# Blanking expert regions early, reading two groups' registers at once, and sixteen gather buffers

## The diff under test

The tails are no longer written. Instead the first 128 rows of every region are blanked when attention begins, by four transfers of 16 regions each, and GpSimd's first scatter waits for them. A tile that would run past its expert's end is moved back, so that it ends with the expert's last row (or covers the blanked first rows of a short expert). The rows that a moved tile reads again are masked: in them the number that stands for the tile's expert is raised by a multiple of 64, so that no row matches. This adds a wide table (`again_b`) and four more transposing matrix products, with a third bank of PSUM, and about a dozen VectorE steps to `plan`. Some of its temporaries now lie in buffers of the experts. SyncE reads the registers of two groups at a time, ahead of all waits of the first of the two, and for group 0 ahead of the wait for the last scatter. `combine` has a buffer for each of its 16 fetches; fetch t is issued when fetch t - 8 has landed, sums are formed in place in `hT`, and stores are issued after all fetches.

```diff
@@ plan
+        dve.wait_ge(made, 7)
+        step(nc.vector.tensor_scalar(at_half[:, :], at_row[:, :], float(HP * NE), -float(HP * NE),
+                                     ALU.is_ge, ALU.mult))
+        step(nc.vector.tensor_tensor(at_half[:, :], at_half[:, :], at_row[:, :], ALU.add))
+        for last, width in ((last_s, P), (last_h, HP)):
+            nc.vector.scalar_tensor_tensor(out=last[:, :], in0=base[:, :], scalar=-float(width), in1=region[:, :],
+                                           op0=ALU.add, op1=ALU.max).then_inc(lasted, 1)
...
+        step(nc.vector.tensor_tensor(li[:, :], tr[:, :], li[:, :], ALU.min))
+        step(nc.vector.tensor_tensor(again[:, :], tr[:, :], li[:, :], ALU.subtract))
+        step(nc.vector.tensor_scalar(again_b[:, :, :], again[:, :].unsqueeze(2).to_broadcast([P, HB, P]), float(NE),
+                                     None, ALU.mult))
+        nc.vector.tensor_tensor(tr[:, :], li[:, :], valid[:, :], ALU.mult).then_inc(cols, 1)
...
+        pe.wait_ge(*psP3_free)
+        for h in range(HB):
+            nc.tensor.matmul(psP3[:, h * P:(h + 1) * P], again_b[:, h, :], ident[:, :], start=True, stop=True)
...
-    def clear_tails(eng, engine, first):
-
-        eng.wait_ge(tails_ok, 1)
-        eng.wait_ge(made, 6)
-        with eng.Fori(0, NE // 2 // 4) as t:
-            rows = nc.values_load_multi_w_load_instructions(
-                tails[0:1, bass.ds(t * 4 + first, 4)], engines=(engine,), min_val=0, max_val=NE * REGION - P)[1]
-            for row in rows:
-                eng.dma_start(xs[bass.ds(row, HP), :], zeros[:, :]).then_inc(tailed, 16)
+    def on_sp_first(sp):
+
+        sp.wait_ge(made, 7)
+        firsts = xs.rearrange("(e r) d -> r e d", r=REGION)[0:P]
+        for e in range(0, NE, 16):
+            sp.dma_start(firsts[:, e:e + 16, :], zeros[:, :].unsqueeze(1).to_broadcast([P, 16, ROW]))\
+              .then_inc(blanked, 16)
 
     def on_sp(sp):
-        clear_tails(sp, mybir.EngineType.SP, 0)
-        sp.wait_ge(tailed, 16 * NE)
         sp.wait_ge(planned, 8)
@@ attend_and_route
     def on_sp(sp):
 
+        plan_sp_first(sp)
         sp.wait_ge(gated, 2 * B)
...
         def s5e(b, q, k):
             if k == 0:
+                if b == 0:
+                    pool.wait_ge(*blanked)
                 pool.wait_ge(noted, b * 2 + 2)
@@ experts
     def on_sp(sp):
-        entered(sp)
+        ahead = []
 
         def load(g, q):
+            if g % 2 == 0:
+                first = min(g, NMIX) * (GR + 1) + max(g - NMIX, 0) * GR
+                ahead.extend(read(mybir.EngineType.SP, tile_row, first, 2 * (GR + is_mixed(g)), NE * REGION - P))
+            if g == 0:
+                entered(sp)
             need(sp, rows_T, g - 1)
             need(sp, placed_k, g - 1)
-            first = min(g, NMIX) * (GR + 1) + max(g - NMIX, 0) * GR
-            rows = read(mybir.EngineType.SP, tile_row, first, GR + is_mixed(g), NE * REGION - P)
+            rows = [ahead.pop(0) for n in range(GR + is_mixed(g))]
@@ combine
-        for t in range(NB):
-            fetch(t)
+        for t in range(pairs):
+            need(sp, fetched[t % NF], 16 * (t // NF))
+            sp.dma_start(yg[:, t].rearrange("p j k d -> p j (k d)"), ys_v[t]).then_inc(fetched[t % NF], 16)
         for t in range(pairs):
             sp.wait_ge(done, t + 1)
             sp.wait_ge(copied, t + 1)
-            sp.dma_start(out_v[t], acc[:, t % NB]).then_inc(stored[t % NB], 16)
-            if t + NB < pairs:
-                fetch(t + NB)
+            sp.dma_start(out_v[t], acc[:, t]).then_inc(stored, 16)
```

More of the change, by code:

```diff
@@ L283, with plan @@
 PLACE0 = BLOCKS * P
-def plan(nc, mem, sem, ctx, xs, psP, psP2):
+def plan(nc, mem, sem, ctx, xs, psP, psP2, psP3, psP3_free):
     base, ident, iota = mem["base"], mem["ident"], mem["iota"]
     tile_e, tile_row, tile_eb, nowhere = (mem[n] for n in ("tile_e", "tile_row", "tile_eb", "nowhere"))
-    HB = -(-HALVES // P)
+    HB, HS = -(-HALVES // P), 2 * ALONE // P
     def sb(name, shape, dt=F32):
@@ L307, in plan @@
     first = sb("p_first", [P, HB])
-    cmp, cmp2 = sb("p_cmp", [P, HB, NE]), sb("p_cmp_rest", [P, HB, NE])
+    cmp, cmp2 = (mem["wide"][2][:, n * HB * NE:(n + 1) * HB * NE].rearrange("p (h e) -> p h e", h=HB) for n in range(2))
     te, te2, tr, valid, sh, rest = (sb("p_" + n, [P, HB]) for n in ("te", "te_rest", "tr", "valid", "sh", "is_rest"))
-    tails = sb("p_tails", [1, NE], I32)
-    zeros = sb("p_zeros", [HP, ROW])
-    teb = sb("p_te_bcast", [P, HB, P])
+    last_s, last_h = sb("p_last_whole", [P, NE]), sb("p_last_half", [P, NE])
+    li, again = sb("p_last", [P, HB]), sb("p_read_again", [P, HB])
+    at_row, at_half, skip = sb("p_at_row", [P, 1]), sb("p_at_half_row", [P, 1]), sb("p_skip", [P, HALVES])
+    zeros = sb("p_zeros", [P, ROW])
+    teb, again_b = (mem["wide"][0][:, n * HB * P:(n + 1) * HB * P].rearrange("p (h k) -> p h k", h=HB)
+                    for n in range(2))
     er = sb("p_te_row", [1, HALVES])
     pk = sb("p_packed", [1, 2 * NMIX + NG - NMIX])
-    made, chain, turned, tails_ok, tailed = (sem("p_made"), sem("p_step"), sem("p_turned"), sem("p_tails_ok"),
-                                             sem("p_tailed"))
+    made, chain, turned = sem("p_made"), sem("p_step"), sem("p_turned")
+    blanked, lasted, skipped = sem("p_blanked"), sem("p_lasted"), sem("p_skipped")
     cols = sem("p_cols_ok")
@@ L329, in on_pool @@
                        allow_small_or_imprecise_dtypes=True).then_inc(made, 1)
+        nc.gpsimd.iota(at_row[:, :], [[0, 1]], base=0, channel_multiplier=NE,
+                       allow_small_or_imprecise_dtypes=True).then_inc(made, 1)
     def on_dve(dve):
@@ L344, in by_expert @@
             return row.unsqueeze(1).to_broadcast([P, HB, NE])
-        dve.wait_ge(made, 6)
-        nc.vector.tensor_copy(tails[0:1, :], base[0:1, :]).then_inc(tails_ok, 1)
+        dve.wait_ge(made, 7)
[5 more added lines that the diff above has]
+                                           op0=ALU.add, op1=ALU.max).then_inc(lasted, 1)
         step(nc.vector.tensor_tensor(cnt[:, :], base[:, :], region[:, :], ALU.subtract))
@@ L371, in on_dve @@
         step(nc.vector.tensor_tensor(cmp[:, :, :], by_expert(iota[:, :]), by_half(te[:, :]), ALU.is_equal))
+        dve.wait_ge(lasted, 2)
+        step(nc.vector.tensor_tensor(cmp2[:, 0:HS, :], cmp[:, 0:HS, :],
+                                     last_s[:, :].unsqueeze(1).to_broadcast([P, HS, NE]), ALU.mult))
+        step(nc.vector.tensor_tensor(cmp2[:, HS:, :], cmp[:, HS:, :],
+                                     last_h[:, :].unsqueeze(1).to_broadcast([P, HB - HS, NE]), ALU.mult))
+        step(nc.vector.tensor_reduce(li[:, :], cmp2[:, :, :], AX.X, ALU.add))
         step(nc.vector.tensor_tensor(cmp2[:, :, :], by_expert(ends[:, :]), by_half(rest[:, :]), ALU.mult))
@@ L378, in on_dve @@
         step(nc.vector.tensor_tensor(tr[:, :], tr[:, :], sh[:, :], ALU.add))
-        nc.vector.tensor_tensor(tr[:, :], tr[:, :], valid[:, :], ALU.mult).then_inc(cols, 1)
+        step(nc.vector.tensor_tensor(li[:, :], tr[:, :], li[:, :], ALU.min))
[3 more added lines that the diff above has]
+        nc.vector.tensor_tensor(tr[:, :], li[:, :], valid[:, :], ALU.mult).then_inc(cols, 1)
         dve.wait_ge(turned, 1)
@@ L391, in on_dve @@
         MA = NMIX * (GR - 1)
[L392 to L395, removed]
+        nc.vector.tensor_scalar(skip[:, 2 * ALONE:], psP3[:, 2 * ALONE:HALVES], at_half[:, 0:1], 0.0,
+                                ALU.subtract, ALU.max).then_inc(skipped, 1)
+        nc.vector.tensor_scalar(skip[:, 0:2 * ALONE], psP3[:, 0:2 * ALONE], at_row[:, 0:1], 0.0,
+                                ALU.subtract, ALU.max).then_inc(skipped, 1)
+        dve.wait_ge(skipped, 2)
+        whole, over = psP[:, :], skip[:, :]
+        nc.vector.tensor_tensor(mixed(tile_eb[:, :], GR)[:, :, 0:GR - 1],
+                                alone(whole)[:, 0:MA].rearrange("p (g n) -> p g n", n=GR - 1),
+                                alone(over)[:, 0:MA].rearrange("p (g n) -> p g n", n=GR - 1), ALU.add)\
+          .then_inc(planned, 1)
+        nc.vector.tensor_tensor(tile_eb[:, NMIX * GR:], alone(whole)[:, MA:], alone(over)[:, MA:], ALU.add)\
+          .then_inc(planned, 1)
         for h in range(2):
             r = slice(h * HP, (h + 1) * HP)
-            nc.vector.tensor_copy(mixed(tile_eb[r, :], GR)[:, :, GR - 1], shared(psP[r, :])[:, :, h])\
-              .then_inc(planned, 1)
+            nc.vector.tensor_tensor(mixed(tile_eb[r, :], GR)[:, :, GR - 1], shared(psP[r, :])[:, :, h],
+                                    shared(skip[r, :])[:, :, h], ALU.add).then_inc(planned, 1)
         rows = psP2[0:1, :]
@@ L425, in on_pe @@
         mm.then_inc(turned, 1)
-    def clear_tails(eng, engine, first):
-        eng.wait_ge(tails_ok, 1)
-        eng.wait_ge(made, 6)
-        with eng.Fori(0, NE // 2 // 4) as t:
-            rows = nc.values_load_multi_w_load_instructions(
```

(61 more changed lines are left out.)

## The computation

```python
h = tok_pool(x)                          # 16 positions -> 1
h = h + attention(layernorm(h))
x = layernorm(h)                         # of the feed-forward part, per token:
probs = softmax(x @ Wr)                  # 64 experts
top_w, top_i = top_k(probs, 6)
top_w = top_w / sum(top_w)
routed = sum over the 6 chosen e: (silu(x @ Wg[e]) * (x @ Wu[e])) @ Wd[e] * top_w[e]
shared = sum over 2 shared experts, the same form
out = h + shared + routed + x
```

## Where the time went without the edit

| what | value |
|---|---|
| time, median of 3 runs (lowest to highest) | 1046.09 us (1045.19 to 1046.58) |
| time of the profiled execution | 1044.6 us |
| span of the profiled execution | 1042.7 us |
| GpSimd busy in the span | 688.7 us (66%) |
| TensorE busy in the span | 824.8 us (79%) |
| row loads of the experts (SyncE issues) | 192 of 128 rows, 64 of 64 rows |
| indirect stores to `ys` (GpSimd) | 224 of 128 rows, mean 958 ns busy |
| indirect scatters to `xs` (GpSimd) | 192 of 128 rows, mean 1,024 ns busy |
| fetches of `combine` | 16 of 768 KB |

### Profiler output for the unedited kernel

How to read it: one execution, slowest core, us unless ns; L and a number is a source line. 1 busy time by engine, 2 the same in 40 slices (tenths; PEclk the granted TensorE clock), 3 DMA queues, 4 the chain that set the end, 5 groups by cost and what they waited for, 6 DMA issues and landing times. The chain is left out here.

```text
span 1042.7 us, 17788 instructions
## 1 busy us (share of the span) xinstructions
PE 824.8 (79%) x3862; PEld 554.1 (53%) x3862; DVE 705.6 (68%) x2009; ACT 542.3 (52%) x1171; POOL 688.7 (66%) x733
## 2 busy tenths in 40 slices
PE   6999999999467887887888864148888788887647
PEld 3555555554234454554554532137777677776546
DVE  3999999999687888878878455124444444444347
ACT  4777777777266575665665442023333333333348
POOL 2999999999511056777676677607767667777720
PEclk9999999999588899999998997569999999999969
DMA  5334334332000001111111177423333334444278
GB/s 201 140 121 151 131 123 154 126 124 77 1 0 1 0 26 43 42 42 48 37 47 45 45 304 300 120 54 107 97 104 102 94 105 117 109 110 110 82 264 318
DMA packets 79322, 110.01 MB, mean 106 GB/s; under 512 B 13328, under 2 KB 50576, under 8 KB 78224
## 3 DMA queue, kind: packets, MB, share of 16 engines
q1 hardware_dynamic: 63376, 79.55, 23.4%
q0 software_dynamic: 13312, 28.47, 8.2%
q10 hardware_dynamic: 2560, 1.15, 0.5%
HBM read 76.28 MB, written 32.83 MB: 105 GB/s over the span
## 5 line engine op out<-in xcount | busy, mean ns | idle before, releaser
L1305 POOL DMA_INDIRECT ys<-wide,e_dest x224 | 214.6, 958 | 107.6 <-issue 56.1
L999 POOL DMA_INDIRECT xs<-scatter_rows,r_slot_int x192 | 196.6, 1024 | 76.1 <-issue 53.0
L208 POOL TENSOR_TENSOR x_weighted<-x_T,x_exp 128x512 f32<-128x512 f32 x128 | 162.6, 1271 | 28.4 <-ACT x_exp L200 28.4
L162 PE MATMUL ps_logit<-x_T,tok_wT_sb 128*128 128x512 f32 x256 | 132.1, 598 | 0.0
L1334 PE MATMUL ps_out<-arena,wide 128*128 x384 | 102.1, 407 | 29.3 <-ACT half_x_hi L1370 21.7
L1376 ACT ACTIVATE wide<-ps_out 128x256 f32<-128x256 f32 x112 | 43.0, 384 | 132.6 <-PE ps_out L1334 99.7
L154 PEld LDWEIGHTS ps_xT<-ident,x_in 128*128 128x128 f32 x512 | 64.9, 143 | 76.0 <-issue 75.4
L180 ACT ACTIVATE x_T<-ps_xT 128x512 f32<-128x512 f32 x128 | 76.4, 597 | 53.6 <-PE ps_xT L154 53.6
L170 PE MATMUL ps_logit<-x_max_bias,x_minus 128*128 128x512 f32 x192 | 98.6, 595 | 0.9 <-ACT x_max_bias L187 0.9
L1334 PEld LDWEIGHTS ps_out<-arena,wide 128*128 128x128 f32 x384 | 71.2, 197 | 50.7 <-issue 42.5
L233 DVE TENSOR_REDUCE x_max<-ps_logit 128x32 f32<-128x512 f32 x128 | 87.7, 685 | 14.4 <-PE ps_logit L162 14.3
(11 more groups left out here) (240 smaller groups left out, 1843.7 us busy)
## 6 DMA issues: line engine op xcount, KB each, us to landing
x_in<-in_x SPq DMA_DIRECT2D x32, 1024.0 KB, 5.2
e_rows<-xs SPq DMA_DIRECT2D x192, 70.0 KB
arena<-ys SPq DMA_DIRECT2D x16, 768.0 KB, 10.1
arena<-in_gu SPq DMA_DIRECT2D x4, 2048.0 KB, 21.2
arena<-in_down SPq DMA_DIRECT2D x4, 1024.0 KB, 23.7
ys<-wide,e_dest POOLq DMA_INDIRECT x224
xs<-scatter_rows,r_slot_int POOLq DMA_INDIRECT x192
e_rows<-xs SPq DMA_DIRECT2D x64, 35.0 KB
```

Source lines behind the costliest of these rows:

```text
L162: nc.tensor.matmul(psL[v % R][:, :], wT[:, :], xT[:, v, :], start=True, stop=True)\
L208: nc.gpsimd.tensor_tensor(xe[:, v % R, :], xT[:, v, :], ex[:, v % R, :], ALU.mult)\
L999: nc.gpsimd.indirect_dma_start(out=xs, out_offset=bass.IndirectOffsetOnAxis(ap=sli[:, q, k:k + 1], axis=0), in_=rows[:, q, k // K, :], in_ ...
L1305: pool.indirect_dma_start(out=ys, out_offset=bass.IndirectOffsetOnAxis(ap=dest[:, q, n:n + 1], axis=0), in_=yb[:, q, n, :], in_offset=None ...
```

## Measured

Faster: a run takes 1.6% less time than it did.

The changed kernel takes 1028.64 us (median of 4 runs, 1027.53 to 1030.18). The kernel before, on the same chip, takes 1045.64 us. The ratio is 0.9844, with a 95% interval of 0.9818 to 0.987: 1.6% faster, about 17 us.

What follows compares the result with a forecast made beforehand. GpSimd's train of 224 indirect stores, needing 281 us of its 294, was taken as the bound from about 640 us on. Savings of 6.7 + 11 + 1 = 19 us off 1046 gave 1027 us, 8 in 10 between 1021 and 1035.

Steps and rivals of the forecast that it cites:

- Entry: After the last scatter: first row load follows its landing, about 677.8 us instead of 684.55, 6.7 us earlier.
- Train of stores: GpSimd's 224 indirect stores: SyncE falls below GpSimd's 5.05 us per group, removing 11 of 13 us of waiting.
- reading ten at once shares the fixed first 1.1 us: SyncE's register reads between row loads: ten registers read together pay the first 1.1 us once; five took 2.58 us.
- Tail: Combining at the end: VectorE's gapless additions can't speed up with sixteen buffers; only the last tail shrinks, some 1 us.
- The longer plan and the masks lie off the path: Before and during the train: longer plan hides behind some 15 us of scatter; masks and added vector steps cost nothing.
- The way to a slower kernel: At attention's start: blanking lands 25 us after the first scatter is ready, attention slips equally, 1052 us; slower given 0.03.

## Afterwards

### Why the prediction was right, and where it was not

The forecast was 1027 us, 19 us less than before; 1028.64 us and about 17 us less were measured. Between the two profiled executions, 15.2 us apart, the entry (from the last scatter to the first store) gives 7.0 us, the train of stores 5.8, the tail 1.8 and the stretch ahead of the last scatter 0.65. The gain has two main causes of about the same size: the late tail writes are gone, which alone shortens the entry by 5.8 us, and SyncE's register reads hold up the train 5.8 us less. Before, 64 blank tails were written at addresses that only the final counts give. They landed at 682.09 us, and only then did SyncE read registers and issue the first row load, at 684.55, which was 10.1 us after the start of the last scatter. In the changed kernel that distance is 2.75 us. With the early blanking but the register reads of the kernel before, the first store came 22.3 us after the last scatter, 5.8 us sooner than before.

- *Entry, forecast 6.7 us: right.* The first load was expected to follow the landing of the last scatter, and it does, 0.24 us behind it. Measured to the first load it is 7.4 us, to the first store 7.0. The forecast took 675.40 us for the issue of the last scatter before; that is its end, it starts at 674.44. Of the 7.0 us the early blanking gives 5.8, and reading the registers ahead of the wait for the scatter the other 1.2. The order matters more once ten registers are read at a time: reading those ten behind the wait, and changing nothing else, moved the first store back by 3.6 us and the time to 1032.8 us.
- *Train of stores, forecast 11 us: 5.8 us measured, about half.* The mechanism was right: SyncE's register reads paced the stores. With the reads alone put into the kernel before, the train fell from 294.0 to 288.9 us. With the reads alone taken out of the changed kernel it was 296.0 us. The step that failed is that "reading ten at once shares the fixed first 1.1 us". No such fixed part was found: the first instruction of a read takes longer with more words. Five words took 1.1 us from most places in the table and 0.54 us from every fourth; ten took 2.2 or 1.0 us. The same 1.1 us that was taken for a start-up cost was five words from an unaligned place (a column that does not begin at a multiple of 16 bytes in the table). So SyncE fell from 5.49 only to 5.23 us per mixed group, not below GpSimd's 5.06 us for four stores, and its reads went on pacing the train. When only the place of the row numbers was changed, so that every read begins at a multiple of 16 bytes, no first instruction took over 1.30 us, SyncE's pace was 5.01 us and the train 284.5 us. The time was 1024.1 us; its ratio to the kernel before, 0.9815, has an interval that overlaps the change's, so it is the train that shows this.
- *A part of the train's gain was given back.* The first 128 stores, those of the mixed groups, took 7.5 us less (166.3 us instead of 173.8). In the last 24 groups, which have no halves, GpSimd had hardly waited before. Now these last 96 stores take 121.9 us instead of 120.15. One case is seen in the timeline of the changed kernel. VectorE waits 4.05 us for a store to land, and TensorE, which waits for VectorE, stands for 1.94 us. Then eight products take 3.67 us, which took 1.99 in the group before, and the next store comes 0.26 us late. The granted clock over the slow products is 0.53, against 1.00 over the eight at 921.62: close to the lower of TensorE's two levels (1.2 and 2.4 GHz) instead of the higher. From 911 to 921 us TensorE had been busy for 9.1 us. Over these last 96 stores the mean granted clock was 0.93 before and is 0.90 now. A lower mean does not make stores late by itself: in the kernel before with the new reads alone it was 0.89, and there the 96 stores took 120.45 us. This was read from the traces; no run was made to test it, and the cause of the lost 1.75 us is not shown.

```profile
921.62 1.99 PE L1366 MATMUL ps_out<-arena,wide 128*128 x8 [0.44 <-ACT wide L1399]
...
925.96 0.16 DVE L1454 TENSOR_TENSOR e_dest<-e_place,e_off 128x4 int32<-128x4 f32 x1 [4.05 <-DMA ys<-wide,e_dest]
...
926.88 0.66 PE L1375 MATMUL ps_ring<-ident,wide 128*128 128x128 f32 x4 [1.94 <-DVE wide L1425]
...
927.85 3.67 PE L1366 MATMUL ps_out<-arena,wide 128*128 x8 [0.32 <-issue]
...
933.33 0.96 POOL L1337 DMA_INDIRECT ys<-wide,e_dest  x1 [0.56 <-ACT wide L1416]
```

- *Tail, forecast some 1 us: right in kind, 1.8 us.* VectorE's additions fill 35.3 us with either number of buffers. ScalarE's half of the tokens ended 1.8 us behind them before, and level with them in the changed kernel. With the combination of before put back into the changed kernel, ScalarE ended 1.5 us behind again, and the tail was 45.95 us against 44.31. It was put back as a whole, so the buffers, the place of the sums and the order of the stores are not told apart.
- *The longer plan and the masks lie off the path: right.* The plan's added vector steps ran while GpSimd still had scatters to issue. SyncE read the first registers at 664.7 us, 9 us before the last scatter.
- *The way to a slower kernel, a late blanking, did not come about.* The four transfers had landed by 300 us; the first scatter starts at 375.4 us, as before.

The parts do not add up. By the medians, the reads taken alone gave 0.3%, and all the rest 0.3%, but together 1.6%. By the profiled spans the gap is smaller: 4.8 and 6.1 us alone, 15.2 together. At the entry the reads alone cost 1.1 us, since ten registers then stand behind the late tails, and the rest alone gave 5.8; together they gave 7.0. With the ten registers read behind the wait for the scatter, the first store of the changed kernel came 3.6 us later: reading ten is free only while SyncE waits for the scatter anyway. In the train the kernel without the reads was 2 us slower than the kernel before it; what made that, and how much of the rest is the difference between chips and executions, stays open.

### What to carry to other kernels

When a loop's pace is set by a sequencer that only reads registers and issues transfers, look at how the time of one read goes with the number of words and with where they lie before counting on a shared start, and try an aligned table. Move writes that need late data (here addresses from final counts) to where they need none, and put register reads ahead of a long wait rather than behind it. Forecast a gain from faster feeding only down to the pace of the next engine, and look at which engine then begins to wait.

### What was not expected of the hardware

In these runs the register load of SyncE takes longer with more words, and longer from an unaligned place. The view of that line in the kernel before (ns, min/median/max; 32 reads of five words, 24 of four):

```profile
L1258 SPq TENSOR_LOAD <-tile_row x56: 294/525/1215, 682.1 to 969.8; - x56
```

The mixed groups' reads begin at column 5g of a table of 4-byte words, so every fourth begins at a multiple of 16 bytes. The chain of the kernel before shows the first instruction of each read, here of groups 3 to 8:

```profile
698.16 1.07 SPq L1258
...
703.49 0.54 SPq L1258
...
708.65 1.16 SPq L1258
...
714.66 1.10 SPq L1258
...
720.03 1.15 SPq L1258
...
725.51 0.56 SPq L1258
```

Groups 4 and 8 (columns 20 and 40) take half as long. From such a place four words take about 0.30 us, five 0.54, eight (in the changed kernel) 0.53 and ten about 1.0 (0.94 to 1.07, and 1.29 once); from any other place five take 1.1 and ten 2.2, which is 0.22 us a word. The Trainium skill, page "Runtime: NRT & Kernel Launch", section "Instruction fetch mechanics", gives about 200 ns per register for such a load, even in bulk. The trace agrees at the unaligned places (0.22 us, from a table in on-chip memory), and differs at the aligned ones, where ten words cost about 0.1 us each.
